# A gated output by head in the transposed layout, with its weights fetched during the attention

### What does this kernel compute?

```python
o = gsa2_scan(q, k, v, w, g, beta)
gate = rs(h @ Wg1 @ Wg2 + bg2, DV)                       # 16 heads of 128
o = o * jax.lax.rsqrt(jnp.mean(o * o, axis=-1, keepdims=True) + EPS)
o = o * norm_w * jax.nn.sigmoid(gate)
o = o.reshape(o.shape[0], o.shape[1], -1)
return o @ Wo                                            # 2048 -> 256
```

### What was edited?

The gated output is written anew. Its five weights are loaded at the start of the attention, into tiles that live from there on. The gate is computed by head, with the head's channels on the partitions and 512 tokens in the free dimension, so that the bias is a bias of the tanh on ScalarE, per partition, and the matmul with a row of ones falls away. The squares are summed by ScalarE's accumulator head by head, and the reciprocal root is made by an integer first guess on VectorE and three Newton steps on GpSimd in place of ScalarE's square root. The rows of `o` are scaled in place before they are transposed, and the gate is multiplied in when VectorE takes the transposed blocks out of PSUM. The scaling of `Wo` by `norm_w` goes from VectorE to GpSimd. TensorE's order becomes: the whole gate of the first 512 tokens, tile 0 transposed; then for each tile t, four heads of the second half's gate (while t < 4), the transposes of tile t+1, the projection of tile t. All tiles are written out one after another without a loop.

```diff
-def slot_attention(nc, hT, w, consts, beta_rows, g_dram, o_dram, l_all):
+def slot_attention(nc, hT, w, consts, beta_rows, g_dram, o_dram, l_all, ahead):
...
+            for dst, src in ahead:
+                sp.dma_start(dst, src, allow_slow_non_contiguous=True).then_inc(S["ahead_in"], 16)
...
+            sp.wait_ge(S["ahead_in"], 16 * len(ahead))
...
-def gated_output(nc, x, hT, w, ident, o_dram, l_all, loads):
...
+def gated_output(nc, x, hT, G, ident, o_dram, l_all, loads):
...
+    GH = 4
+    NG = H // GH
+    HALVES = B * T // 512
+    PER = TILES // HALVES
...
+        ps_gate = ph.ps("ps_gate", [P, 2, 512])
+        ps_turn = ph.ps("ps_turn", [P, NG, GH, P])
+        ps_out = ph.ps("ps_out", [P, 2, 512])
...
+            for t in range(TILES):
+                if t >= 2:
+                    sp.wait_ge(S["turned"], NG * (t - 1))
+                sp.dma_start(o[:, t % 2].rearrange("p h d -> p (h d)"), o_dram[t]).then_inc(o_in[t % 2], 16)
+                if t == 1:
+                    for dst, src in loads:
+                        sp.dma_start(dst, src).then_inc(S["loaded"], 16)
...
+            def gate(half, heads):
+                pe.wait_ge(S["f"], half + 1)
+                for h in heads:
+                    q = half * H + h
+                    after(pe, S["th"], q - 1)
+                    nc.tensor.matmul(ps_gate[:, q % 2], wg2[:, h * D:(h + 1) * D], fT[:, half], start=True, stop=True)\
+                        .then_inc(S["gate"], 1)
+
+            def turn(t):
+                pe.wait_ge(S["on"], t + 1)
+                for q in range(NG):
+                    after(pe, S["yT"], NG * (t - 1) + q + 1)
+                    for j in range(GH):
+                        last = nc.tensor.transpose(ps_turn[:, q, j, :], o[:, t % 2, q * GH + j, :], ident)
+                    last.then_inc(S["turned"], 1)
+
+            def project(t):
+                pe.wait_ge(S["wo_scaled"], 1)
+                after(pe, S["x"], t - 1)
+                for h in range(H):
+                    if h % GH == 0:
+                        pe.wait_ge(S["yT"], NG * t + h // GH + 1)
+                    last = nc.tensor.matmul(ps_out[:, t % 2, 0:HID], yT[:, t % 2, h, :], wo[:, h, :], start=h == 0, stop=h == H - 1)
+                last.then_inc(S["out"], 1)
+
+            for half in range(HALVES):
                 for k in range(KC):
+                    last = nc.tensor.matmul(ps_out[:, half], wg1[:, k, :], hT[:, k, half * 512:(half + 1) * 512],
                                             start=k == 0, stop=k == KC - 1)
                 last.then_inc(S["f_raw"], 1)
+            gate(0, range(H))
+            turn(0)
+            for t in range(TILES):
+                if t < NG:
+                    gate(1, range(t * GH, (t + 1) * GH))
+                if t + 1 < TILES:
+                    turn(t + 1)
+                project(t)
         @blk.scalar
...
-                    dst = ps_gate[:, q * G:(q + 1) * G, :]
-                    nc.tensor.matmul(dst, f[:, par, :], wg2[:, q * 512:(q + 1) * 512], start=True, stop=False)
-                    last = nc.tensor.matmul(dst, ones[:], bg2[:, q * 512:(q + 1) * 512], start=False, stop=True)
...
+            def gate(half, heads):
+                if half == 0:
+                    act.wait_ge(S["bias_set"], 1)
+                for h in heads:
+                    q = half * H + h
+                    act.wait_ge(S["gate"], q + 1)
+                    nc.scalar.activation(th[:, half, h, :], ps_gate[:, q % 2], ACT.Tanh, bias=half_bias[:, h:h + 1], scale=0.5)\
+                        .then_inc(S["th"], 1)
+
+            def squares(t):
+                act.wait_ge(o_in[t % 2], 16 * (t // 2) + 16)
+                after(act, S["ms"], t - 1)
+                for h in range(H):
+                    after(act, S["ss"], H * t + h - GH + 1)
+                    nc.scalar.activation(square[:, h % GH], o[:, t % 2, h], ACT.Square, accum_out=ss[:, t % 2, h:h + 1])\
+                        .then_inc(S["ss"], 1)
+
+            for half in range(HALVES):
+                act.wait_ge(S["f_raw"], half + 1)
+                nc.scalar.activation(fT[:, half], ps_out[:, half], ACT.Copy).then_inc(S["f"], 1)
+            act.wait_ge(S["f"], HALVES)
+            gate(0, range(H // 2))
+            squares(0)
+            gate(0, range(H // 2, H))
+            squares(1)
+            for t in range(TILES):
+                if t < NG:
+                    gate(1, range(t * GH, (t + 1) * GH))
+                if t + 2 < TILES:
+                    squares(t + 2)
         @blk.vector
...
+            nc.vector.memset(half3[:], 1.5).then_inc(S["half3_set"], 1)
+            nc.vector.tensor_scalar(half_bias[:], bg2[:], 0.5, None, ALU.mult).then_inc(S["bias_set"], 1)
             nc.vector.scalar_tensor_tensor(el2[:], l_all[:], EPS, l_all[:], ALU.mult, ALU.mult).then_inc(S["el2_ready"], 1)
             dve.wait_ge(S["el2_ready"], 1)
+            def guess(t):
+                dve.wait_ge(S["ss"], H * (t + 1))
+                nc.vector.scalar_tensor_tensor(ms[:], ss[:, t % 2], 1.0 / D, el2[:, :, t], ALU.mult, ALU.add).then_inc(S["ms"], 1)
+                dve.wait_ge(S["ms"], t + 1)
+                nc.vector.tensor_scalar(bits[:].bitcast(I32), ms[:].bitcast(I32), 1, None,
+                                        ALU.logical_shift_right).then_inc(S["bits"], 1)
+                after(dve, S["rrms"], t - 1)
+                nc.vector.tensor_scalar(nhalf[:, t % 2], ms[:], -0.5, None, ALU.mult)
+                dve.wait_ge(S["bits"], t + 1)
+                nc.vector.tensor_scalar(y0[:, t % 2].bitcast(I32), bits[:].bitcast(I32), -1.0, float(0x5f3759df),
+                                        ALU.mult, ALU.add).then_inc(S["guess"], 1)
+
+            def scale(t):
                 dve.wait_ge(S["rrms"], t + 1)
+                nc.vector.tensor_tensor(o[:, t % 2], o[:, t % 2], nwt[:, t % 2, 3].unsqueeze(2).broadcast_to([P, H, D]), ALU.mult)\
+                    .then_inc(S["on"], 1)
+
+            def gated(t):
+                half, at = t // PER, t % PER * P
+                for q in range(NG):
+                    dve.wait_ge(S["turned"], NG * t + q + 1)
+                    if q == 0:
+                        dve.wait_ge(S["th"], H * (half + 1))
+                        after(dve, S["out"], t - 1)
+                    heads = slice(q * GH, (q + 1) * GH)
+                    nc.vector.scalar_tensor_tensor(yT[:, t % 2, heads], th[:, half, heads, at:at + P], 1.0, ps_turn[:, q],
+                                                   ALU.add, ALU.mult).then_inc(S["yT"], 1)
+
+            def add(t):
                 dve.wait_ge(S["out"], t + 1)
+                nc.vector.tensor_tensor(x[:, t], x[:, t], ps_out[:, t % 2, 0:HID], ALU.add).then_inc(S["x"], 1)
+
+            guess(0)
+            scale(0)
+            guess(1)
+            gated(0)
+            scale(1)
+            for t in range(TILES):
+                if t + 1 < TILES:
+                    gated(t + 1)
+                if t + 2 < TILES:
+                    guess(t + 2)
+                    scale(t + 2)
+                add(t)
             dve.wait_ge(S["x"], TILES)
+
+        @blk.gpsimd
+        def _(pool):
+            nc.gpsimd.tensor_scalar(wo[:].rearrange("p h n -> p (h n)"), wo[:].rearrange("p h n -> p (h n)"),
+                                    norm_w[:, 0:1], 0.5, ALU.mult, ALU.mult).then_inc(S["wo_scaled"], 1)
+            pool.wait_ge(S["half3_set"], 1)
+
+            def newton(t):
+                pool.wait_ge(S["guess"], t + 1)
+                after(pool, S["on"], t - 1)
+                y, tmp = y0[:, t % 2], nwt[:, t % 2]
+                for it in range(3):
+                    k = 11 * t + 4 * it
+                    dst = (tmp[:, 2], tmp[:, 1], tmp[:, 3])[it]
+                    nc.gpsimd.tensor_tensor(tmp[:, 0], y, y, ALU.mult).then_inc(S["n"], 1)
+                    pool.wait_ge(S["n"], k + 1)
+                    nc.gpsimd.tensor_tensor(tmp[:, 0], tmp[:, 0], nhalf[:, t % 2], ALU.mult).then_inc(S["n"], 1)
+                    pool.wait_ge(S["n"], k + 2)
+                    nc.gpsimd.tensor_tensor(tmp[:, 0], tmp[:, 0], half3[:].broadcast_to([P, H]), ALU.add).then_inc(S["n"], 1)
+                    pool.wait_ge(S["n"], k + 3)
+                    last = nc.gpsimd.tensor_tensor(dst, y, tmp[:, 0], ALU.mult)
+                    last.then_inc(S["n"] if it < 2 else S["rrms"], 1)
+                    if it < 2:
+                        pool.wait_ge(S["n"], k + 4)
+                    y = dst
+            for t in range(TILES):
+                newton(t)
...
-        slot_attention(nc, hT, w, consts, beta_rows, g_dram, o_dram, l_all)
+        G = {"wg1": sb("wg1", [P, KC, D]), "wg2": sb("wg2", [P, H * D]), "bg2": sb("bg2", [P, H]),
+             "norm_w": sb("norm_w", [P, 1]), "wo": sb("wo", [P, H, HID])}
+        ahead = [(G["wg1"][:], w["L0_attn_a_Wg1"].rearrange("(k p) n -> p k n", p=P)),
```

(65 more changed lines are left out.)

### What did one profiled run look like?

How to read it: one execution, slowest core, us unless ns; L and a number is a source line. 1 busy time by engine, 2 the same in 40 slices (tenths; PEclk the granted TensorE clock), 3 DMA queues, 4 the chain that set the end, 5 groups by cost and what they waited for, 6 DMA issues and landing times. The chain is left out here.

```text
span 2301.0 us, 31647 instructions
## 1 busy us (share of the span) xinstructions
PE 1962.8 (85%) x11112; PEld 1478.1 (64%) x11112; DVE 1171.9 (51%) x2793; ACT 925.8 (40%) x2020; POOL 394.0 (17%) x628
## 2 busy tenths in 40 slices
PE   5158989989988989899899988688889987788998
PEld 2027778777777777777777777255556653675665
DVE  3544666666666666666666653222244431364442
ACT  4534555555555555555555543233322212212121
POOL 0002233233323332332323231000000000000000
PEclk9678999999999999999999998577799997897999
DMA  1510000010010000000000000810000000000000
GB/s 62 147 47 1 28 1 29 29 30 1 28 30 14 15 30 28 2 29 28 30 1 28 19 10 2 234 55 37 0 1 1 0 0 32 1 1 0 1 0 19
DMA packets 75314, 60.54 MB, mean 26 GB/s; under 512 B 9666, under 2 KB 71683, under 8 KB 73731
## 3 DMA queue, kind: packets, MB, share of 16 engines
q1 hardware_dynamic: 75140, 58.33, 8.5%
HBM read 40.50 MB, written 17.83 MB: 25 GB/s over the span
## 5 line engine op out<-in xcount | busy, mean ns | idle before, releaser
L411 PE MATMUL gsa_V<-hT,gsa_weights 128*128 128x512 f32 x512 | 246.5, 626 | 96.1 <-DMA gsa_weights<-in_L_attn_a_Ww 50.2
L667 DVE SCALAR_TENSOR_TENSOR gsa_raw<-gsa_pieceT,gsa_taps,gsa_raw 128x1022 f32<-128x1022 f32 (+2 forms) x192 | 253.7, 1321 | 24.4 <-ACT gsa_raw L557 22.0
L708 DVE TENSOR_TENSOR gsa_PT<-gsa_UL,gsa_FT 128x128 f32<-128x128 f32 x256 | 56.5, 283 | 371.7 <-PE gsa_UB L485 266.5
L1169 PE MATMUL ffn_ps_up<-w_up,ffn_hc 128*128 128x512 f32 x512 | 235.5, 604 | 0.0
L411 PEld LDWEIGHTS gsa_V<-hT,gsa_weights 128*128 128x128 f32 x512 | 96.5, 199 | 211.2 <-issue 204.7
L794 POOL TENSOR_TENSOR gsa_XT<-gsa_FT,gsa_wT 128x128 f32<-128x128 f32 x256 | 224.4, 906 | 0.0
L792 POOL TENSOR_TENSOR gsa_XT<-gsa_FT,gsa_wT 128x256 f32<-128x256 f32 x64 | 46.7, 729 | 861.0 <-ACT gsa_FT L602 861.0
L456 PE MATMUL gsa_V<-const,gsa_g 128*128 128x128 f32 x1280 | 164.9, 276 | 0.0
L1235 ACT ACTIVATE ffn_tg<-ffn_ps_up 128x512 f32<-128x512 f32 x64 | 38.3, 598 | 297.2 <-PE ffn_ps_up L1169 297.2
L1169 PEld LDWEIGHTS ffn_ps_up<-w_up,ffn_hc 128*128 128x128 f32 x512 | 93.8, 193 | 99.6 <-issue 99.6
L456 PEld LDWEIGHTS gsa_V<-const,gsa_g 128*128 128x128 f32 x1280 | 154.4, 193 | 0.0
(11 more groups left out here) (247 smaller groups left out, 3792.6 us busy)
## 6 DMA issues: line engine op xcount, KB each, us to landing
g_scratch<-decay_g SPq DMA_DIRECT2D x16, 512.0 KB, 3.0
gsa_g<-g_scratch SPq DMA_DIRECT2D x16, 512.0 KB, 4.2
o_scratch<-gsa_o SPq DMA_DIRECT2D x16, 512.0 KB, 3.1
gate_o<-o_scratch SPq DMA_DIRECT2D x8, 1024.0 KB, 4.8
gsa_weights<-in_L_attn_a_Wq SPq DMA_DIRECT2D x16, 128.0 KB, 2.7
gsa_weights<-in_L_attn_a_Wk SPq DMA_DIRECT2D x16, 128.0 KB, 2.7
gsa_weights<-in_L_attn_a_Wv SPq DMA_DIRECT2D x16, 128.0 KB, 2.7
gsa_weights<-in_L_attn_a_Ww SPq DMA_DIRECT2D x16, 128.0 KB, 2.8
```

Of the source, the lines that this page charges most:

```text
L411: last = nc.tensor.matmul(Vproj[:, x * T:(x + 1) * T], weights[:, hp, names.index(order[p]), k, :], hT[:, k, x * T:(x + 1) * T], start=k = ...
L667: nc.vector.scalar_tensor_tensor(raw[:, :, back:T], pieceT[:, :, 0:T - back], taps[:, hp, j, KW - 1 - back:KW - back], raw[:, :, back:T], ...
L708: last = nc.vector.tensor_tensor(right(PT[:, x], size), together(UL[:, x], size), right(FT[:, e, 1 + x], size), ALU.mult)
L1169: last = nc.tensor.matmul(ps_up[:, q % 2, c * EQ // 2:(c + 1) * EQ // 2, :], hc[:, par, k], W["up"][:, k, q * EQ + c * EQ // 2:q * EQ + (c ...
```

### What were the times without the change?

| | |
|---|---|
| time, median of 3 runs | 2298.43 us (2294.83 to 2304.9) |
| span of the profiled execution | 2301.0 us |
| busy share: TensorE, VectorE, ScalarE, GpSimd | 85%, 51%, 40%, 17% |
| stage of the gated output, from the attention's last store to the next layer norm | 1437.0 to 1677.4 us |
| granted TensorE clock from 1453.3 to 1497.0 us | 0.50 |
| one load of a tile of `o` (1 MB), issue to landing, median | 4.8 us |
| eight transposes in this stage at the 2.4 GHz level | 1.09 us |
| ScalarE activation that also sums 128 elements (L635), one after another | every 0.35 us |
| small GpSimd operation of the attention's Newton iteration | 0.20 us |

### What did the forecast say?

TensorE was taken to set the length of the gated output's stage. Work and waits of 79 us plus 24 us of clock less 7 us of new costs gave 96 us saved, so 2202 us, range 2180 to 2226 us.

### Faster or slower?

Run time went down by 4.6%.

| | before | after |
|---|---|---|
| time, median of 4 runs each | 2301.66 us (2294.83 to 2307.26) | 2199.86 us (2196.36 to 2201.25) |
| ratio, 95% interval | | 0.954 (0.9515 to 0.9565) |
| span of the profiled execution | 2301.0 us | 2194.5 us |
| stage of the gated output, attention's last instruction to the next layer norm | 240.4 us | 130.6 us |

The change makes the kernel 102 us faster. In the two profiled executions the stage gives 109.8 us; the phases ahead of it took 2.5 us less (1437.0 against 1434.5 us), those behind it 5.8 us more (623.6 us from 1677.4 on, 629.4 us from 1565.1 on).

A forecast was written before the change was run, and what follows sets the result against it.

The forecast's parts named there:

- The bias matmuls: In the gated output: removing these matmuls from TensorE saves the 47.3 us it is busy with them.
- The low clock at the start: Gated output: gapless TensorE at 2.4 GHz would give 40 us; 24 counted, since the stage still begins at 1.2 GHz.
- The weights, 12 us: Gated output's first matmul waits 16.7 us for weights; fetched in the attention, about 4 us remain, saving 12 us.
- Waits, 20 us: Gated output: transposing a tile ahead and projecting one behind frees about 20 us of waits in transposes, gates and projections.
- New costs, 7 us: Normaliser chain shows about 2 us for each of the last three tiles, 6 us; a later table load adds 1.3 us.
- The table load in the next layer norm: In the layer norm after the gated output: a table load adds 1.3 us.

### Why was the prediction right, and where it was right for another reason?

The kernel took 2199.86 us where 2202 us was forecast; the gated output's stage fell from 240.4 to 130.6 us. The main cause is the 64 one-row matmul instructions that added the bias: with these alone left out the stage took 184.3 us, 56.1 us of the 109.8 us, and with them put back into the changed kernel as extra matmuls the kernel took 2257.4 instead of 2199.9 us. Fetching the weights earlier on top gave 10.2 us, and order and layout the last 43.5 us, 33.6 us of them by ScalarE's order alone.

- **The bias matmuls, forecast as 47 us of work: near in size (56.1 us), wrong in kind.** With each replaced by a matmul of 128 rows, as many and as wide, the stage already fell by 32.5 us, and leaving these out as well gave only 23.6 us more. So more than half of what they cost went away with not one matmul less. Two things were seen. With one-row and 128-row matmuls alternating, the granted clock stayed at 0.50, the 1.2 GHz level, from 1453.2 to 1497.3 us, although TensorE was busy for 38.4 of these 44.1 us; with 128 rows throughout it was up 4 us after the first matmul. And at the 2.4 GHz level a matmul started every 1.06 us with alternating rows, every 0.86 us without. How the 32.5 us divide between the two was not measured.
- **The low clock at the start, put down to the idle start: this step failed.** The prediction took 24 of 40 us of clock, since the stage would begin at 1.2 GHz. The changed kernel does begin there, but is at 1.00 after 3.5 us, and its gates, projections and transposes are 40.6 us shorter (up to 6 us of it closer starts, by the 0.2 us above). The idle time ahead is not what held the clock down: the kernel with 128-row matmuls in place of the one-row ones had 17.2 us of it, the kernel before 16.7 us. In the changed kernel with one-row matmuls added, the clock fell from 1.00 to 0.50 with TensorE busy for 52.0 of 52.0 us. The Trainium skill, "TensorE: Matmul & The Clock Gate", Part 1, says that "the default state is throttled, and activity releases the throttle". The changed kernel's start agrees (up after 3.5 us); those 52.0 us do not, if activity is the busy time of the profile, and the measurement decides: here a TensorE that the profile counts as busy neither raised the clock nor kept it.
- **The weights, 12 us: right.** Fetching them in the attention, on top of leaving out the bias, shortened the stage by 10.2 us, and the first matmul waited 4.4 instead of 17.2 us. What the loads cost the attention is open: in the changed kernel it ended 2.5 us earlier than before, but over all profiles it ended at 1424.4 to 1437.0 us without them and at 1434.2 to 1442.0 us with them, so a cost of some us cannot be ruled out.
- **Waits, 20 us, and the clock that goes with them: the largest term after the bias, and too small.** Without bias and with the weights ahead the stage was 174.1 us; TensorE waited 27.7 us in the transposes for ScalarE's copies out of PSUM, and the projections behind these waits took 74.2 us, against 57.4 us in the changed kernel. Moving the copies ahead of the next tile's tanh in ScalarE's order, and nothing else, brought the stage to 140.5 us: waits of 10.8 us and projections of 59.1 us. These 33.6 us are half wait (16.9 us), half shorter projections and transposes (17.1 us): a projection behind a wait of 3.11 us took 9.65 us, behind one of 0.25 us the 7.17 us of the higher clock. In 8.2 of the 10.8 us left, the copies stood behind squares that waited for a tile's load.
- **The layout: a way to be rid of the bias matmuls, and little besides.** By the ratio to the kernel before, the old layout without bias, with weights ahead and copies first (0.9545) cannot be told from the changed kernel (0.954). In the stage the changed kernel is 9.9 us ahead. But the old layout cannot leave out the bias, and another way of adding it there was not tried; in the turned one it is ScalarE's per-partition bias and costs TensorE nothing.
- **New costs, 7 us: right for the last tiles, too small in sum.** The chain of load, squares, Newton steps and scaling made TensorE wait 3.3 us for tile 5 and 0.8 us each for tiles 6 and 7, 4.9 us where 6 were forecast. Not forecast: 6.7 us in which gates waited for a tanh behind squares, and 3.3 us at tile 1. That is 14.9 us in the stage. The table load in the next layer norm, forecast at 1.3 us, cost nothing: it ran beside VectorE's statistics, and the square root behind it started 3.3 us after the layer norm's first instruction in both kernels. Yet the phases behind the stage took 5.8 us more (629.4 us, against 623.6 to 624.6 us in the five profiles with the old gated output). 1.8 us of this fall in the first 38 us, the layer norm and the start of the experts (granted clock 0.77 instead of 0.86) and 3.0 us at their end (0.90 instead of 1.00); why the clock was lower there is not shown.

So the sum came out near (96 us forecast, 102 us measured) partly by luck. Faster matmuls gave 40.6 us where 24 were counted, and the old waits for ScalarE, 26.6 us, vanished whole where 20 were counted; against that stand 14.9 us of new waits where 6 were forecast, and 5.8 us behind the stage where 1.3 were.

### What carries over to other kernels?

A matmul of one row that adds a bias takes TensorE as long as one of 128 rows and as many columns (826 against 831 ns), and here it cost more than that: alternating with 128-row matmuls it went with a granted clock of 0.50, for 44 us in the kernel before and for 52 us in the changed one. Not every such stretch did: in the kernel before, the 8.4 us of gates from 1506.8 us ran at the higher level. Put a bias where it costs TensorE nothing (a per-partition operand of the activation that empties PSUM, the memory that matmuls write to), and if a low granted clock stands beside a busy TensorE, look at the rows of its matmuls as well as for gaps. Then look at the order of the engine that empties PSUM: copies behind the next tile's work cost another 33.6 us, half of it in slower matmuls after the wait.

### What did the hardware show beyond this?

With matmuls of one and of 128 rows in turn, TensorE's weight loads started with their own matmul, not during the one before; a matmul of 512 columns in two passes started every 1.06 us, against 0.86 us in 128-row matmuls, both at a granted clock of 1.00. Weight loads of the kernel before, then of the run with 128 rows:

```profile
1507.90 0.29 PEld L1013 LDWEIGHTS gate_ps_gate<-gate_bg,gate_ones 1*128 1x128 f32 x2 [0.76 <-issue]
1508.95 0.30 PEld L1012 LDWEIGHTS gate_ps_gate<-gate_wg,gate_f 128*128 128x128 f32 x2 [0.76 <-issue]
```

```profile
1446.46 0.19 PEld L1013 LDWEIGHTS gate_ps_gate<-gate_wg,gate_f 128*128 128x128 f32 x1 [0.24 <-issue]
1446.89 0.19 PEld L1013 LDWEIGHTS gate_ps_gate<-gate_wg,gate_f 128*128 128x128 f32 x1 [0.24 <-issue]
```

That the load does not overlap the matmul before it is the likely reason for the 0.2 us; it was not tried by itself.

The linear attention, which no edit touches, also adds a bias by one-row matmuls, but there two instructions of one row follow four of 128 rows, all of 256 columns. In the kernel before, TensorE was busy with these without a gap from 1928 to 1940 us, at a granted clock of 1.00 (columns as in the earlier trace rows):

```profile
1928.00:1940.00 12.00, 12.00 (x44) 6.87 (x42) 2.29 (x1) 0.00 (x0) 0.00 (x0) 1.00 0.00 0
```

So one-row matmuls did not go with a low clock everywhere; what makes the difference was not tried.
